# Two-layer transformer on one core: three orders changed in the second attention (score products, accumulator copies, GpSimd's subtractions)

## The edit

Three orders are changed; no instruction is added or taken away. On TensorE each transposed score goes ahead of the maxima half beside it. On ScalarE the copy of bank 7 goes from behind the second exponential of its unit to behind the fourth (and behind the casts, where a unit has them). On GpSimd each of the rotations 4 to 7 is followed at once by its subtraction; for 4 to 6 that was so, so only the subtraction of 7 moves, from behind the second split of the maxima to ahead of it.

```diff
@@ attn1_pe
         for i, n in enumerate(beside or (None, None)):
-            for half in range(2):
-                if n is not None:
-                    max_half(n, half)
-                scores(u, 2 * i + half)
+            scores(u, 2 * i)
+            if n is not None:
+                max_half(n, 0)
+            scores(u, 2 * i + 1)
+            if n is not None:
+                max_half(n, 1)
             if i == 0 and u >= 2:
                 values(u - 2)
@@ attn1_act
             act.activation(pt[:, (u % 3) * HG + h, :], ps[:, score_bank(n), :], ACT.Exp, scale=float(HD) ** -0.5).then_inc(S("a1_exp"), 1)
-            if h == 1 and u > 1 and u % NTB == 1:
-                act.wait_ge(S("a1_pv"), u - 1)
-                act.copy(o[:, u // NTB - 1, :], ps[:, 7, :]).then_inc(S("a1_o"), 1)
         if u == 0:
             following(6)
         if u == 4:
             leading(7)
         if u == 5:
             following(7)
+        if u > 1 and u % NTB == 1:
+            act.wait_ge(S("a1_pv"), u - 1)
+            act.copy(o[:, u // NTB - 1, :], ps[:, 7, :]).then_inc(S("a1_o"), 1)
@@ attn1_pool
         pool.tensor_tensor(t[:, 0, :], t[:, 0, :], t[:, 1, :], ALU.add).then_inc(S("a1_r0"), 1)
         pool.wait_ge(S("a1_r0"), n + 1)
+        subtract(n)
@@
     subtract(0)
     subtract(3)
     rotate(4)
-    subtract(4)
     pool.wait_ge(S("a1_v"), NB)
     for st in range(NG):
         values(st)
     rotate(5)
-    subtract(5)
     split_rows(0)
     rotate(6)
-    subtract(6)
     rotate(7)
     split_rows(1)
-    subtract(7)
     split_rows(2)
```

## The program it belongs to

```python
def _L1_attn_ref(x, Wq, bq, Wk, bk, Wv, bv, Wo, bo):
    b, l, e = x.shape                       # 2, 1024, 128; H = 16 heads, HD = 8
    q = (x @ Wq.T + bq).reshape(b, l, H, HD).transpose(0, 2, 1, 3)
    k = (x @ Wk.T + bk).reshape(b, l, H, HD).transpose(0, 2, 1, 3)
    v = (x @ Wv.T + bv).reshape(b, l, H, HD).transpose(0, 2, 1, 3)
    q = _apply_rope(q, cos, sin)
    k = _apply_rope(k, cos, sin)
    scores = jnp.einsum('bhsd,bhed->bhse', q, k) * scale
    attn = jax.nn.softmax(scores, axis=-1)
    out = jnp.einsum('bhse,bhed->bhsd', attn, v)
    return out.transpose(0, 2, 1, 3).reshape(b, l, e) @ Wo.T + bo

x = x + _L0_attn_ref(_layernorm(x, axis=-1), ...)
x = x + _L0_ffn_ref(_layernorm(x, axis=-1), ...)
x = x + _L1_attn_ref(_layernorm(x, axis=-1), ...)
x = x + _L1_ffn_ref(_layernorm(x, axis=-1), ...)
```

## Baseline

| what | value |
| --- | --- |
| time, median of 3 | 891.47 us |
| profiled execution, its own time | 890.96 us |
| its span in the profile | 889.6 us |
| mean granted TensorE clock | 0.903 |
| PE busy | 725.6 us (82%) |
| VectorE (DVE) busy | 680.2 us (76%) |
| ScalarE (ACT) busy | 513.4 us (58%) |
| GpSimd (POOL) busy | 249.2 us (28%) |
| stretch 550 to 600 us: PE, DVE, ACT busy | 48.73, 48.69, 43.94 of 50 us |

### Its profile

One profiled execution on the slowest core, in us unless ns is written; L12 is line 12 of the kernel. 1 busy time (PEld: TensorE's weight loads), 2 busy tenths in 40 slices (PEclk: granted clock), 3 DMA queues, 4 the chain that ended last, 5 costly groups with the idle time before them and its releaser, 6 DMA issues. The chain is left out here.

```text
span 889.6 us, 18627 instructions
## 1 busy us (share of the span) xinstructions
PE 725.6 (82%) x7062; PEld 348.8 (39%) x7062; DVE 680.2 (76%) x1355; ACT 513.4 (58%) x1012; POOL 249.2 (28%) x297
## 2 busy tenths in 40 slices
PE   6999968888517999937887999999999999935880
PEld 3333246643416999924111211222212122325870
DVE  7878975456885555548796899999999998875555
ACT  3744522465503444444335888888888889923553
POOL 0130010304026777561652200100000100006773
PEclk9999989987657999977758999999999999976995
DMA  3440010000281111131878031404030000032113
GB/s 98 101 91 3 1 25 5 5 2 1 96 308 40 52 49 49 37 106 51 230 156 228 2 66 21 84 3 85 20 67 3 2 2 3 11 120 77 52 49 99
DMA packets 40624, 55.60 MB, mean 62 GB/s; under 512 B 12552, under 2 KB 28048, under 8 KB 39896
## 3 DMA queue, kind: packets, MB, share of 16 engines
q1 hardware_dynamic: 36568, 46.28, 19.5%
q0 software_dynamic: 3968, 8.13, 3.2%
HBM read 35.45 MB, written 14.75 MB: 56 GB/s over the span
## 5 line engine op out<-in xcount | busy, mean ns | idle before, releaser
L1030 DVE TENSOR_REDUCE arena<-psum 128x1 f32<-128x1024 f32 x256 | 300.7, 1216 | 23.8 <-PE psum L916 20.4
L1169 ACT ACTIVATE arena<-psum 128x512 f32<-128x512 f32 x512 | 264.0, 605 | 47.0 <-PE psum L935 47.0
L935 PE MATMUL psum<-arena 59*128 59x512 bf16 x512 | 170.8, 391 | 7.9 <-DMA arena<-scr_m 7.0
L916 PE MATMUL psum<-arena 56*128 56x512 bf16 x512 | 164.6, 408 | 13.6 <-DVE arena L1030 8.3
L946 PE MATMUL psum<-arena 128*32 128x512 f32 x1024 | 138.6, 614 | 0.0
L371 PE MATMUL psum<-arena 128*128 128x128 f32 x808 | 107.6, 280 | 0.4 <-DVE arena L422 0.4
L916 PEld LDWEIGHTS psum<-arena 56*128 56x128 bf16 x512 | 30.7, 96 | 186.6 <-DVE arena L1030 179.4
L371 PEld LDWEIGHTS psum<-arena 128*128 128x128 f32 x808 | 101.4, 197 | 0.7 <-DVE arena L422 0.7
L487 POOL DMA_INDIRECT rows_y<-arena x62 | 66.0, 1065 | 31.8 <-DVE arena L436 18.7
L1237 POOL TENSOR_SCALAR arena<-arena 128x16 f32<-128x16 f32 x16 | 4.1, 255 | 246.1 <-DVE arena L1030 246.0
L482 POOL DMA_INDIRECT arena<-rows_x,arena x62 | 61.0, 984 | 28.3 <-issue 16.4
(11 more groups left out here) (317 smaller groups left out, 1068.5 us busy)
## 6 DMA issues: line engine op xcount, KB each, us to landing
arena<-scr_k SPq DMA_DIRECT2D x15, 448.0 KB
arena<-scr_q SPq DMA_DIRECT2D x15, 448.0 KB
arena<-in_f_up SPq DMA_DIRECT2D x1, 4096.0 KB, 13.6
arena<-rows_y SPq DMA_DIRECT2D x12, 256.0 KB, 4.9
scr_q<-arena SPq DMA_DIRECT2D x6, 384.0 KB, 3.6
arena<-in_f_down SPq DMA_DIRECT2D x1, 2048.0 KB, 20.0
rows_x<-xn SPq DMA_DIRECT2D x2, 1024.0 KB, 15.0
arena<-in_f_up SPq DMA_DIRECT2D x1, 2048.0 KB, 9.6
```

The costliest lines, as they stand in the source:

```text
L916: mm = pe.matmul(ps[:, bank + half, :], q[rows, k, h, (qh * 4 + qt) * P:(qh * 4 + qt + 1) * P], kk[rows, k, h, half * BLK:(half + 1) * BLK ...
L935: pe.matmul(ps[:, score_bank(n), :], kk[0:KA, k, h, kb * P:(kb + 1) * P], q[0:KA, k, h, qh * BLK:(qh + 1) * BLK], start=True, stop=True).t ...
L1030: dve.tensor_reduce(mx[:, qh, h * 4 + qt:h * 4 + qt + 1], ps[:, bank:bank + 2, :].rearrange("p a b -> p (a b)"), X, ALU.max).then_inc(S("a ...
L1169: act.activation(pt[:, (u % 3) * HG + h, :], ps[:, score_bank(n), :], ACT.Exp, scale=float(HD) ** -0.5).then_inc(S("a1_exp"), 1)
```

## Expected

VectorE was taken to set the pace beside the maxima in layer 1's attention. The sum was 891.5 + 6 (copies) + 2 (later store) + 0.5 (swap) = 900 us, range 894.5 to 904.

## On the chip

New time over old: 1.0051, so slower.

The changed kernel takes 896.42 us (median of 10 runs, 895.12 to 901.73); the kernel before takes 892.09 us over 10 runs on the same chips (889.46 to 898.72). The ratio is 1.0051, with a 95% interval of 1.0027 to 1.0076: on the 891.47 us of before that is 4.5 us slower (2.4 to 6.8). The profiled execution of the changed kernel has a span of 897.0 us, and a mean granted clock of 0.894, where the profile before has 0.903; single executions of the changed kernel spread from 0.888 to 0.899. From 500 to 700 us the granted clock was 1.00 in both profiles.

The account below looks back on a forecast made before the run.

Parts of the forecast that it names:

- the main cause: Layer 1 attention, beside the maxima: next values product waits for the later copy; about 0.5 us each, 13 copies, about 6 us.
- the three terms: Added to 891.5 us: about 6 us for the copies, 2 us for the maxima's later store, 0.5 us for the swap.
- The swap of the score products: TensorE, layer 1 attention: products overlap in pairs ending within some 0.05 us of before; 0 to 1 us.
- the later issue of the maxima's store is passed on whole: Store of the maxima, issued at 478.18 before, goes out near 480.3; about 2 us more.
- The chain up to that store: GpSimd's last subtraction waits for ScalarE's cast, ends 478.65; split adds 1.4 us; VectorE's transpose goes from 474.35 to about 480.1.
- The other side that I named: Values product has room, rows land as early, VectorE's 13 waits of 0.23 us go: 888.5 us; faster by over 0.2%: 0.07.

## Afterwards

### Why the prediction was right

I predicted 900 us (894.5 to 904) and slower with a chance of 0.87; the changed kernel took 896.42 us, against 892.09 us for the kernel before on the same chips. Direction and range hold, and so does the main cause. The size does not: I had added 8.5 us, and 4.5 us came. One of the three terms had the wrong sign and one was too small, and these two errors cancel in part; that part is luck.

**Main cause: the copy of the accumulator bank stands one exponential too late.** ScalarE copies the bank in which the values products accumulate, and the next values product must not start before. The prediction said that the values product must wait for the end of the copy, that the next maxima tile stands behind it in TensorE's queue, and that VectorE has no time to spare, so that each copy costs about 0.5 us. That is what happened. VectorE's wait at each copy went from 0.23 to 0.73 us in the changed kernel. With the copy alone moved behind the fourth exponential, the wait was 0.74 us and the kernel 7.8 us slower (5.2 to 10.3). Moved one place further still, the wait was 1.23 us and the kernel 16.6 us slower. Moved only behind the third exponential, the wait was 0.25 us and the time did not change (ratio 1.0005, 0.998 to 1.0029). So the cost begins between the third and the fourth place, and after that every exponential ahead of the copy adds its whole 0.5 us.

**The size of that term was a little low.** I counted 13 copies beside the maxima and wrote about 6 us. VectorE's waits show 14 of them: 14 x 0.50 = 7.0 us, and the copy alone lengthened the stretch of the maxima by 7.20 us.

**The swap of the score products: right in that it does next to nothing, though a hair below the 0 to 1 us given.** Alone it shortened the stretch by 0.32 us and left the time the same (ratio 1.0, 0.9972 to 1.0027). A score product and a maxima half use different partitions and start within 0.01 us of each other, so in most places their order sets nothing.

**The step that failed: that the later issue of the maxima's store is passed on whole, 2 us.** The chain up to that store was right: the subtraction on GpSimd waits for a cast on ScalarE, VectorE's transpose waits for it (5.38 us in the changed kernel), and the store is issued later. But the issue did not set the landing. Before, the store was issued while the DMA engines still worked on earlier stores, those of the query and key parts, and landed 4.7 us after issue; in the changed kernel it was issued 1.7 us later, counted from the first transpose, and landed 2.3 us after issue. With nothing changed but the issue of that store, held back by 1.84 us in the kernel before, the load behind it moved by 0.20 us and TensorE's wait went from 5.87 to 6.0 us. So the 2 us were never there. (The run with the store held back is a single one, read from its trace.) With GpSimd's order alone changed, the stretch of the maxima became 1.40 us shorter. Its time (ratio 0.9995, 0.9971 to 1.002) cannot show that, and its profiled span was 889.6 us as before, because the stretch began 1.24 us later. VectorE's wait of 5.65 us for the rows had turned into one of 5.42 us for its transpose, and 1.2 us of smaller waits behind it went away. Why they went away stays open. Two things differ and no run separates them: TensorE worked at the low level of its clock for 1.1 us less after its stall, and VectorE had two tiles ready when its own stall ended, where it had none ready after the stall for the rows.

**The sum.** Between the first and the last transpose, alone: 7.20 - 1.40 - 0.32 = 5.48 us; together 5.14 us; the time of the whole kernel moved by 4.5 us (2.4 to 6.8). My terms were 6 us for the copies, 2 us for the later store and 0.5 us for the swap. The other side that I named, in which the third exponential, no longer behind the copy, frees VectorE from its 0.23 us waits, did not come: with the copy behind the third exponential the waits stayed at 0.25 us, since the copy's own end then held the values product as long.

### What to carry to other kernels

When an operation that frees a buffer is moved within an engine's queue, compare its new end with the moment at which its consumer could start anyway, and then see what stands behind that consumer in its own in-order queue: up to that moment the move is free (the copy behind the third exponential), past it every place costs its full length as often as it recurs (0.5 us, 14 times). An engine that is 98% busy in a stretch (VectorE here, 48.9 of 50 us from 500 to 550 us) is a good place to look for such a wait, but the idle total of its costliest line is not: for the reductions it was 23.8 us before and 23.2 us after, because 7.0 us came at the copies while a wait of 5.65 us moved to the line of the transpose and about 1 us of smaller waits went. A DMA that is issued later need not land later while earlier transfers are still ahead of it: look at how long it took to land before adding its delay to a sum.

### What the runs showed of the hardware that I had not expected

While earlier stores were still being worked off, the time at which the small stores had landed hardly depended on when they were issued. Issued 25.63, 27.38 and 27.47 us after the first transpose, in the kernel before, with GpSimd's order alone changed, and with the store alone held back, the four stores of 3 KB landed a median of 4.7, 2.5 and 2.9 us later, and the load that waits for all of them was issued at 31.84, 31.54 and 32.04 us.

Stalls of the same length need not cost the same. Two stalls of nearly the same length (VectorE's 5.65 us for the rows in the kernel before, and 5.42 us for its transpose with GpSimd's order alone changed) left different waits behind them, 2.81 us and 1.83 us. TensorE was idle for 5.87 and 5.73 us in them. In the first the granted clock was 0.50 from 488 to 492 us, after the rows had arrived at 486.74; in the second it was 0.50 from 481 to 485 us, while the rows were still in flight, and 1.00 from 489 us. The second stall also left two finished tiles in the two pairs of banks, the first left none. Which of the two made the difference is not shown.
